# The exponential of a late score tile bank by bank, with two sums

## The edit

For tiles 4 to 7 the exponential is two instructions, one for each PSUM bank, each with its own sum; VectorE adds the two sums ahead of the reciprocal. The score product of tiles 5 to 7 waits for the first half of the exponential before it, and ahead of its second bank for the second half.

```diff
+        bank_sums = sb("bank_sums", [P, ST - TC, 2])
...
+        exp_half, sum_ready = sem("exp_half"), sem("sum_ready")
...
                 if t == TC:
                     to = to.rearrange("p (a n) -> p a n", a=2)
+                if t >= TC:
+                    row = score_row(t)
+                    if t == TC:
+                        pieces = [(to[:, at, :], row[:, at, :]) for at in range(2)]
+                    else:
+                        pieces = [(to[:, at], row[:, at])
+                                  for at in (slice(0, CH), slice(CH, (t + 1) * P))]
+                    for k, done in ((0, exp_half), (1, exp_done)):
+                        act.activation(*pieces[k], ACT.Exp, bias=row_max[:, t:t + 1],
+                                       accum_out=bank_sums[:, t - TC, k:k + 1]).then_inc(done, 1)
+                    return
                 act.activation(to, score_row(t), ACT.Exp, bias=row_max[:, t:t + 1],
                                accum_out=row_sum[:, t:t + 1]).then_inc(exp_done, 1)
...
                 dve.wait_ge(exp_done, n + 1)
+                if t >= TC:
+                    dve.reduce_sum(row_sum[:, t:t + 1], bank_sums[:, t - TC, :], AX.X)\
+                        .then_inc(sum_ready, 1)
+                    dve.wait_ge(sum_ready, g * (ST - TC) + t - TC + 1)
                 dve.reciprocal(row_inv[:, t:t + 1], row_sum[:, t:t + 1]).then_inc(inv_ready, 1)
...
-                if n:
+                if t > TC:
+                    pe.wait_ge(exp_half, g * (ST - TC) + t - TC)
+                elif n:
                     pe.wait_ge(exp_done, n - 1 if 0 < t < TC else n)
...
                     diagonal = at + n_keys == (t + 1) * P
+                    if at and t > TC:
+                        pe.wait_ge(exp_done, n)
                     mm = product(row[:, at // n_keys, :] if t == TC else row[:, at:at + n_keys],
```

## The computation

```python
q = rope(xn @ Wq + bq); k = rope(xn @ Wk + bk); v = xn @ Wv + bv   # 32 query heads, 8 kv groups, D = 128
scores = einsum('bgrsd,bgtd->bgrst', q, k) / sqrt(D)               # 2 x 1024 tokens
scores = where(causal, scores, finfo.min)
probs = softmax(scores, axis=-1)
ctx = einsum('bgrst,bgtd->bgrsd', probs, v)
out = x + ctx @ Wo + bo + ffn(xn)                                  # ffn: base, gates, low-rank experts
```

## The kernel as it stood

| what | before |
|---|---|
| median of 3 runs | 378.87 us |
| profiled execution, time | 379.0 us |
| profiled execution, span of the slowest core | 377.1 us |
| spans of the 8 cores | 374.6 to 377.1 us |
| TensorE busy | 347.1 us (92%) |
| VectorE busy | 267.0 us (71%) |
| ScalarE busy | 186.2 us (49%) |
| mean granted TensorE clock | 0.982 to 0.986 of full speed |

### One profiled run, no edit

How to read it: one execution, slowest core, us unless ns; L and a number is a source line. 1 busy time by engine, 2 the same in 40 slices (tenths; PEclk the granted TensorE clock), 3 DMA queues, 4 the chain that set the end, 5 groups by cost and what they waited for, 6 DMA issues and landing times.

```text
span 377.1 us, 5969 instructions; the slowest of 8 cores (374.6 to 377.1 us)
## 1 busy us (share of the span) xinstructions
PE 347.1 (92%) x2176; PEld 305.6 (81%) x2176; DVE 267.0 (71%) x514; ACT 186.2 (49%) x371; POOL 197.8 (52%) x138
## 2 busy tenths in 40 slices
PE   1376999979999999999999999999999999998996
PEld 1274898868898898898988988888989888887785
DVE  3487278867877687868787797678775878775752
ACT  2455424644463555474455445445636535653550
POOL 1436546665284635863574538653657357640660
PEclk9997699999999999999999999999999999999999
DMA  7962011121202203050302030331212031252011
GB/s 183 276 224 86 9 50 63 51 93 73 77 37 58 83 3 111 30 167 2 111 30 93 21 111 2 81 116 21 92 56 86 0 113 33 74 146 86 0 56 57
DMA packets 12701, 28.86 MB, mean 77 GB/s; under 512 B 1536, under 2 KB 1664, under 8 KB 12672
## 3 DMA queue, kind: packets, MB, share of 16 engines
q1 hardware_dynamic: 12672, 28.47, 24.4%
HBM read 27.94 MB, written 0.52 MB: 75 GB/s over the span
## 4 chain that ended last, share of the span: by engine, by line
PE 85%; DVE 7%; DMA 3%; ACT 2%; issue 1%; SPq 1%; ACTq 0%; DVEq 0%
PE ring L1001 36%; PE attended L1001 13%; PE summed_out L1001 13%; PE scores L1001 13%; PE ring L1091 8%; DMA prob<-in_x 3%; DVE crossed L822 2%; DVE rot L819 1%; PE scores L1079 1%; DVE stats L900 1%; ACT prob L702 1%; ACT prob L670 1%; DVE xnT L787 1%; DVE prob L845 1%; PE summed_out L1018 1%
## 5 line engine op out<-in xcount | busy, mean ns | idle before, releaser
L702 ACT ACTIVATE prob<-scores,row_max 128x128 f32<-128x128 f32 (+3 forms) x64 | 47.4, 741 | 78.0 <-DVE row_max L836 78.0
L851 DVE TENSOR_TENSOR probT<-ring,probT 128x512 fp32r<-128x512 f32 (+1 forms) x80 | 49.8, 632 | 22.8 <-ACT probT L608 22.5
L1001 PE MATMUL scores<-kT,qT 128*128 128x512 f32 (+4 forms) x288 | 63.3, 350 | 1.0 <-ACT prob L702 0.8
L1001 PE MATMUL attended<-probT,v 128*128 128x512 f32 (+3 forms) x288 | 62.4, 353 | 1.1 <-DVE probT L851 1.1
L523 POOL TENSOR_TENSOR wo_parts<-wo_raw,wo_parts 128x512 fp32r<-128x512 f32 x28 | 39.7, 1417 | 41.6 <-ACT wo_parts L608 41.6
L608 ACT ACTIVATE probT<-ring 128x512 fp32r<-128x512 f32 (+1 forms) x80 | 43.7, 554 | 34.1 <-PE ring L1091 32.9
L552 POOL TENSOR_TENSOR rot<-rot,crossed 128x512 f32<-128x512 f32 x31 | 40.0, 1291 | 33.0 <-DVE crossed L822 33.0
L1001 PEld LDWEIGHTS attended<-probT,v 128*128 128x128 f32 x288 | 46.7, 189 | 8.5 <-DVE probT L851 2.1
L1001 PE MATMUL ring<-xqT,wq_parts 128*128 128x256 f32 x360 | 47.3, 289 | 6.3 <-DVE xqT L787 6.3
L1001 PEld LDWEIGHTS scores<-kT,qT 128*128 128x128 f32 x288 | 47.2, 189 | 6.2 <-issue 1.0
L1001 PE MATMUL ring<-xnT,wk_parts 128*128 128x512 f32 x192 | 48.9, 405 | 3.3 <-DVE xnT L787 3.3
(11 more groups left out here) (100 smaller groups left out, 421.2 us busy)
## 6 DMA issues: line engine op xcount, KB each, us to landing
wq_raw<-in_wq SPq DMA_DIRECT2D x14, 512.0 KB, 3.6
wo_raw<-in_wo SPq DMA_DIRECT2D x28, 256.0 KB, 3.2
prob<-in_x SPq DMA_DIRECT2D x4, 512.0 KB, 13.2
wk_raw<-in_wk SPq DMA_DIRECT2D x8, 256.0 KB, 4.0
wv_raw<-in_wv SPq DMA_DIRECT2D x4, 512.0 KB, 3.7
cos_sin<-in_tables SPq DMA_DIRECT2D x2, 512.0 KB, 14.9
wq_raw<-in_wbase SPq DMA_DIRECT2D x2, 512.0 KB, 4.8
wq_raw<-in_wo SPq DMA_DIRECT2D x2, 512.0 KB, 3.4
```

The costliest lines, as they stand in the source:

```text
L702: act.activation(to, score_row(t), ACT.Exp, bias=row_max[:, t:t + 1], accum_out=row_sum[:, t:t + 1]).then_inc(exp_done, 1)
L851: dve.tensor_tensor(probT[:, c % PARTS, LO, 0:n], bank("pt", c)[:, 0:n], probT[:, c % PARTS, HI, 0:n].bitcast(f32), ALU.subtract)\
L1001: mm = pe.matmul(to, lhs[a], rhs[b], start=first and n == 0, stop=last and n == 2)
```

## Timing with the edit

New time over old: 1.0092, so slower.

The changed kernel takes 382.55 us (median of 4 runs, 382.12 to 382.90) against 378.9 us for the kernel before beside it: the ratio is 1.0092, 95% interval 1.0075 to 1.0109, so it is slower by 2.8 to 4.1 us, 3.5 us in the middle.

The account below looks back on a forecast made before the run. The prediction took TensorE to bound the kernel through all eight groups. From 378.9 us it added 2.4 us for later transposes and subtracted 0.4 us for the earlier bank release: 380.9 us, range 379.2 to 382.4.

Parts of the forecast that it names:

- the early start of the next score product: Score products of late tiles: releasing the first bank earlier returns at most about 0.9 us of TensorE's waits, half expected.
- the 0.4 us that the sum counted as a gain: The expected half of TensorE's 0.9 us of exponential waits, subtracted in the forecast as 0.4 us for the first bank's earlier release.
- The scaling of tile 7 ends 0.08 us before TensorE's weight load: Middle groups: normalization of the 1,024-column tile ends at 203.43, first transpose's weights load at 203.51; that chain has no slack.
- Two halves in place of one and the sum: Tile 7's chain: two 512-column halves cost 0.26 us more, the sum 0.20 us; normalization ends about 0.45 us later.
- The lead of the weight loads: Late transposes: weight loads run 0.1 us or more ahead, hiding part; 0.35 us counts in each of seven groups, 2.4 us.
- The extra work of the three smaller late tiles: Tiles 4 to 6: normalized well before needed, so their extra work falls into ScalarE's and VectorE's idle time; no cost counted.
- In the last group TensorE comes to the transposes later: Last group: TensorE reaches the late transposes later, so the normalization's delay of about 0.45 us fits; no cost counted.
- each delay counts in full and costs a refill of TensorE besides: Late transposes, the slower case: nothing of the delays is hidden and a refill is added, giving 382.5 us; no separate chance.

## Review

### Why the prediction had the direction right, and where its terms missed

**The main cause.** The kernel became 3.5 us slower, and most of it, 2.9 us, has one cause. The last score tile of each group (tile 7, 1,024 columns) has its exponential, its reciprocal and its scaling on a chain that ended 0.08 us ahead of TensorE's weight load for the late transposes. The change makes this chain longer: by 0.24 us for the second ScalarE instruction and 0.19 us for the addition of the two sums. The weight load comes 0.41 us later, and a middle group takes 40.82 us in place of 40.40 us. With that tile's exponential in one instruction again, and the other three late tiles still split, a middle group took 40.40 us and the kernel 1.0007 of the time before (0.9985 to 1.0030). With that tile alone split, a middle group took 40.82 us and the kernel 1.0103 of the time before (1.0060 to 1.0146). So this cause is shown from both sides. The rest is 0.36 us for the three smaller tiles' sums on VectorE and up to 0.53 us at the end of the run; by the trace's stages that is 3.8 us in all.

**The prediction, step by step.** It forecast 380.9 us, 2.0 us slower, in a range of 379.2 to 382.4 us. The median was 382.55 us, 3.65 us above the kernel beside it: the direction was right, the size too small, and the time came out at the upper edge of the range, 0.15 us above it.

- *TensorE bounds the kernel and hardly waits for an exponential, so the early start of the next score product can give back at most 0.9 us.* The bound held; the 0.4 us that the sum counted as a gain were not there. With the early start undone each stage of the run was the same to 0.05 us. In a middle group the exponential of tile 4 had ended 1.5 us before the next product. In the first and the last group the early start takes 1.5 us of TensorE's waits away, and later waits give them back. After the longest of the last group, 0.63 us, these are for VectorE's queue and for GpSimd's split of the output weights.
- *The scaling of tile 7 ends 0.08 us before TensorE's weight load, so there is no slack.* Right: the delay of 0.43 us moved the weight load by 0.41 us.
- *Two halves in place of one and the sum cost 0.26 and 0.20 us.* Right: 0.24 and 0.19 us in the timeline. With the addition left out, so that a row is divided by its second bank's sum alone, a middle group took 40.64 us in place of 40.82.
- *The lead of the weight loads hides part, so 0.35 us a group count, 2.4 us in seven.* This term was mis-sized: it was 0.42 us in each of six groups and 0.39 us in the seventh, 2.9 us. TensorE's matmuls had been busy until 0.2 us after the weight load; now they stop 0.2 us before it. But the last of the eight transposes ends 1.09 us after the first weight load begins, before and after the change, so what follows them is late by the weight load's whole delay. The lead is no reserve.
- *The extra work of the three smaller late tiles falls into idle time.* This step failed. With those three split and tile 7 whole, the stage ahead of the last row maximum took 33.84 us against 33.65, and in the first group the stage from tile 4's maximum to tile 7's 18.26 us against 18.09. With the addition left out both were gone (33.88 us with tile 7's second half still in it, and 18.10 us), so it is the sums and not the halves.
- *In the last group TensorE comes to the transposes later, and the delay fits.* The delay by itself does fit: before the change the scaling of a core without the long one ended 0.53 us ahead of the weight load there. What failed is what the delay runs into. It moved the scaling behind the start of a GpSimd addition, and the scaling then took 1.47 us instead of 0.75. Before, the two started together, and three of eight cores had a long scaling (22.7 to 22.9 us from the last maximum to the end, against 22.05 to 22.3 us on the others); after, all eight had it (22.8 us). With the additions moved away the stage took 22.02 us.

The sum with the measured terms: 2.9 us for tile 7, 0.17 and 0.19 us for the smaller tiles' sums in the first and the last group, about 0.5 us at the end and nothing gained, 3.8 us. How much of the end counts for the slowest core of a run is not settled, as the core that is slowest before may already have had the long scaling. The run with the additions moved shows 0.78 us less in that stage, but only 0.4 us less in the median, inside the spread, and the ratio to the kernel before was no lower (1.0094 against 1.0092).

The prediction also named 382.5 us, for the case that each delay counts in full and costs a refill of TensorE besides. The measured 382.55 us meets this number by luck. The delays counted in full, but the transposes show no refill on top; what filled the gap is the end of the run and the smaller tiles' sums, which the prediction put at nothing.

### What to carry to other kernels

Where an engine is never idle, look for the other engines' results that arrive just before it takes them, and count how late each may be: 0.08 us between the end of the scaling and the weight load was 0.02 us of slack here. Splitting an instruction helps the consumer of its first half and costs the consumer of the whole a fixed price; check which of the two the bounding engine is waiting for. A wait that is taken away counts only if the next thing is ready earlier too. And what moves by 0.4 us may land on another engine's memory traffic, so look at who runs beside it after the move.

### What the runs showed of the hardware

**VectorE's scaling and a GpSimd addition exclude each other.** The same scaling (128 x 1,024 in SBUF) takes 0.75 us with no addition beside it. With the addition 0.37 us ahead it takes 1.47 us and the addition 1.29; with the addition 0.12 us ahead, as without the sums, it takes 1.72 us. When the scaling starts 0.06 to 0.09 us ahead there are two outcomes. In the kernel before and in the one with tile 7 whole, ten of sixteen cores have 0.75 us for the scaling and 1.82 us for the addition, and six have 1.9 us and 1.29. Whenever the scaling is the one that is held up, it ends some 0.55 us after the addition, however early it began. The Trainium skill, page "SBUF — State Buffer", section "Who interferes with whom", has the rule: the pair of ports that VectorE and GpSimd share is held for a whole instruction by whichever comes first, for `tensor_scalar` in a 2-port mode among others. The traces agree in kind: one of the two is held up each time, and with the addition 0.12 us or more ahead it is the scaling. They add that by the profile's start times a start 0.07 us ahead is no safe margin. The kernel before, core 1, where VectorE won:

```profile
355.54 0.75 DVE L845 TENSOR_SCALAR prob<-prob,row_inv 128x1024 f32<-128x1024 f32 x1
355.61 1.82 POOL L596 TENSOR_TENSOR cos_sin<-cos_sin 128x512 f32<-128x512 f32 x1
```

The kernel before, core 3, where it lost with the same distance:

```profile
354.77 1.92 DVE L845 TENSOR_SCALAR prob<-prob,row_inv 128x1024 f32<-128x1024 f32 x1
354.84 1.30 POOL L596 TENSOR_TENSOR cos_sin<-cos_sin 128x512 f32<-128x512 f32 x1
```

**The clock's share.** In some cores the mean granted clock is 0.88 over 76 to 90 us and 1.00 from then to 118 us, and their group there takes 1.4 us longer (41.8 us against 40.4 before, 42.2 against 40.8 after). On core 2 of the kernel before it is 0.50 of full speed, the lower of the two levels, from 80 to 82 us; matmuls had been busy for 0.8 and 0.7 us of the two stretches of 2 us ahead. Three cores of eight show it before and six after; what decides it wasn't tried, but seven show it with tile 7 in one instruction again, and there the time was as before. The stages used above lie behind it or, in the first group, ahead of it.
